# First attention of a vision tower: a sixth place for split weights, decays in the output's banks, its end on VectorE; residual rows by transfers

## Chip, core and metric

One core of a Trainium2 chip runs the whole program. The metric is the time of one execution in microseconds (us). Before the change it is 413.68 us, the median of three runs (413.22 to 413.84).

## What is computed

The reference is a small vision tower over 16 images of 96 x 96 pixels. Each image becomes 36 patches and two class tokens, so S = 38 tokens of 256 features, T = 608 tokens in all. Four blocks follow, each of the first three added to the residual stream x:

```
x = tokens(patches) + position
x = x + gated_linear_attention(layernorm(x))    # "first attention": 16 heads of 64, causal decay,
                                                # group norm of the output, sigmoid gate, times Wo
x = x + experts_attention(layernorm(x))         # 8 heads, 8 value and 8 output experts chosen by argmax
x = x + attention_over_images(layernorm(x))     # 16 heads of 16, weights with a low rank part
x = x + expert_choice_mlp(layernorm(x))         # 8 experts, each takes its 9 best tokens of each image
```

In the first attention the score of a pair of tokens is multiplied by `decay = exp(cum_i - cum_j)`, a running sum of gate logits. In the last block each expert picks its top 9 of 38 tokens of an image by softmax probability, runs 256 -> 512 -> 256 with silu, and the results are scattered back, weighted by the probability, and added to x.

## The kernel before

Everything stays on the chip. The residual `h` is held feature by feature (128 partitions x 2 x 608). Weight products that need more than one pass are made of three matmuls, high by high, high by low and low by high (lines 744 to 746): a piece of weights is loaded by a transfer into `raw` (3 places, line 601), ScalarE copies it to its high part `w_hi` (`split`, line 1369), GpSimd subtracts to get the low part `w_lo` (`split`, line 2257). There are five places for split pieces, `n % SPLIT`. Piece n can only be split when the piece that held its place has had its last use (`last_use`); a piece of the first attention is last used when its rows of Wo are multiplied, three rounds later.

The first attention runs in eight rounds, two heads each. Round c has on TensorE: q projections (two halves of 304 tokens), weighted values of round c-1 (`weighted0`, L802), k projections, decays of the two heads (three tiles, L863), the output product of round c-3 (`wo`, written to the four `acc` banks), scores for the large groups (L873), half of the gate projection, scores for the small groups (L873), the other half, and the group norm's sums (L811). ScalarE takes the tanh of q and k (L1410), copies the weighted values (L1426) and squares them (L1431), takes twelve exponentials of the decays (L1443), splits a piece, and takes the tanh of the gates (L1453). VectorE finishes q and k (L1825), scales and reduces the last output (L1799 to L1841), multiplies scores by decays (L1852), gates (L1859), and makes the statistics (L1787 to L1792) and the low half (L1868). GpSimd adds the shift (L2273), makes low parts of weights (L2257) and a power (L2282). `SPLITS0` says in which round each piece is split: 5 in round 1, 6 in 3, 7 in 4, 8 in 5, 9 and 10 in 6, 11 in 7, and GpSimd does the last one after the rounds.

PSUM is a ring of four banks plus the four `acc` banks. The order of the tiles is written out in `psum_order`; a tile waits until the tile four places before it in the ring has been read (`open_tile`). Tiles listed in `IN_ACC` go to the `acc` banks and take no place in the ring.

Behind round 7 come, on TensorE, 5 dummy matmuls (`FILL`), the sums, 4 dummies, the output product of round 5, 5 dummies, that of round 6, and that of round 7 in two halves. For them GpSimd adds one shift (L2286) and makes the low halves of rounds 5 and 6 (L2290), and VectorE scales, gates (L1884 to L1899) and makes the low half of round 7 (L1904).

In the third block, 14 dummy matmuls of 192 columns (`FILL2`, L1142) stand between two groups of `weighted2` (L1111, 76 products, 152 matmuls each), after `open_tile` of all four `pv2` tiles. In the last block VectorE works on six groups of tokens in two instructions each, one for four groups of 114 rows and one for two of 76 (`both`). From the probabilities (`probs_t`, L1209) it finds the top nine (L2190 to L2202), TensorE turns their slots (L1222), VectorE makes one-hot picks (L2208), and TensorE gathers the chosen rows (L1234). `residual(k)` (L1170) turns the residual into rows by 32 matmul calls in four portions of 16 matmul instructions, in the `acc` banks, on which the results are then added; VectorE copies the sum out (L2230). Between gather and experts stands the scatter matrix (L1245). The experts are L1259 (up, `hid`) and L1270 (down, `y`), with silu on ScalarE between (L1663).

Of the kernel before, what the change touches and what calls it, by code (L numbers as in the profile page):

```python
# [55 lines left out]
NX = 20500  # L56
# [20 lines left out]
def psum_order():  # L77
# [119 lines left out]
    add("act", "x_tok", 1)  # L197
    add("dve", "probs_t")
    add("act", "x_tok", 2)
    add("dve", "rank_t")  # L200
    for g in BY_HALF:
        add("dve", "gather", g)
# [62 lines left out]
FILL2 = 14  # L265
SPLITS0 = {0: (), 1: (5,), 2: (), 3: (6,), 4: (7,), 5: (8,), 6: (9, 10), 7: (11,), 8: (), 9: ()}
# [6 lines left out]
def build(nc, io):  # L273
    with ExitStack() as ctx:
# [14 lines left out]
        w_lo = sb("w_lo", [128, SPLIT, PIECE], F32R)  # L289
        act_hl = sb("act_hl", [128, 2, NACT], F32R)  # L290
# [87 lines left out]
        assert cut.at <= NX  # L378
        fro = sb("fro", [128, 16])
# [43 lines left out]
        x_tok = y_tok.rearrange("p b n -> p (b n)")[:, 0:6 * D].rearrange("p (g n) -> p g n", g=6)  # L423
        y_t = cut(KC * B * E3 * CAP, "p (k b e c) -> p k b e c", k=KC, b=B, e=E3)
        scatter_t = cut(T + PAD)
        hid = [cut(4 * B * CAP) for _ in range(2)]
        cut(2 * HT * KC)
        res = pick_space.rearrange("p (k n) -> p k n", k=4)
        top8, next8, ninth = (cut(8) for _ in range(3))
# [6 lines left out]
        w_mlp = [cut(PIECE) for _ in range(3)] + [raw[:, i, :] for i in range(RAW)]  # L436
# [106 lines left out]
        res_done = sem("res_done")  # L543

# [42 lines left out]
        def _(sp):  # L587
# [51 lines left out]
            for m in range(2 * E3):  # L639
                if m == 0:  # L640
                    sp.wait_ge(wo_added, 2)
                elif 3 <= m < 6:
# [13 lines left out]
        def _(pe):  # L656
# [93 lines left out]
            def piece(*name):  # L750

                n = PIECE_NO[name]
                pe.wait_ge(lo_done, n + 1)
                return w_hi[:, n % SPLIT, :], w_lo[:, n % SPLIT, :]
# [58 lines left out]
            for c in range(C0):  # L813
# [51 lines left out]
                if c >= 3:  # L865
                    wo(c - 3).then_inc(wo_mms, 1)
# [296 lines left out]
            def residual(k):  # L1163

                for p in range(2):
                    for kc in range(KC):
                        for t in range(2):
                            b = 4 * k + 2 * p + t
                            at = kc * T + b * S
                            mm(four[k][64 * t:64 * t + 64, D * p + 128 * kc:D * p + 128 * kc + 128],  # L1170
                               h_all[:, at:at + 64], ident, start=(p == 0 and kc == 0), stop=True, skip_group_check=True)
# [47 lines left out]
            mm(p[0:GMAX, 128:256], constb("ident")[0:GMAX, 0:GMAX], constb("other_image")[0:GMAX, :],  # L1219
               start=False, stop=True, skip_group_check=True)  # L1220
# [3 lines left out]
            residual(2)  # L1224
# [1228 lines left out]
```

## Time and profile before

| | |
|---|---|
| median of three runs | 413.68 us (413.22 to 413.84) |
| the profiled execution's own time | 415.8 us |
| its span, first to last instruction | 413.5 us |
| TensorE matmuls busy | 387.8 us (94%) |
| VectorE, ScalarE, GpSimd busy | 281.1, 193.8, 82.5 us |
| mean granted TensorE clock | 0.991 |

The page is one profiled execution, with times from the first instruction on. A row of the timeline gives start, duration, engine, line, operation, what is written and read, how many instructions are merged, and in brackets the idle time before, with what ended it. Where instructions are merged the duration is from the first start to the last end.

### The profile page before, as it was taken

The page shows a single profiled execution, that of the slowest core. Times are in us where ns is not written, and L with a number is a line of the kernel's source. Part 1 is how long each engine was busy: PE and PEld are TensorE (multiplying, and loading weights), DVE is VectorE, ACT ScalarE, POOL GpSimd, SP SyncE. Part 2 cuts the span into 40 slices and gives each one's busy share as a digit, 9 for nine tenths or more (in the row PEclk, how much of TensorE's full clock was granted, in tenths as well). Part 3 has the DMA queues.
Part 4 walks back from the last instruction along what each step waited for, and adds up shares of the span by engine and source line. Part 5 has one row for each costly group of instructions (what it writes and reads, how often), then busy time and mean ns, then how long its engine had stood idle before and what let it go on. Part 6 is the DMA issues. An engine that isn't in the chain of part 4 may idle for free.

```text
span 413.5 us, 8856 instructions
## 1 busy us (share of the span) xinstructions
PE 387.8 (94%) x3524; PEld 338.0 (82%) x3524; DVE 281.1 (68%) x572; ACT 193.8 (47%) x449; POOL 82.5 (20%) x57
## 2 busy tenths in 40 slices
PE   8999889999999789999999999998899979899996
PEld 5677788888888458889989999998895867799993
DVE  0496367857797987769984997799598686540112
ACT  1487676446777447761424354135305553422123
POOL 0344054606663512410000002000000040020000
PEclk9999999999999999999999999999899998999999
DMA  8916210100110010694442366265100000006812
GB/s 292 355 45 204 77 52 0 52 2 26 53 52 28 1 51 8 188 287 136 123 118 81 88 188 183 52 188 205 44 2 0 3 3 5 2 2 197 267 46 101
DMA packets 15401, 39.37 MB, mean 95 GB/s; under 512 B 2617, under 2 KB 3769, under 8 KB 15233
## 3 DMA queue, kind: packets, MB, share of 16 engines
q1 hardware_dynamic: 13776, 37.58, 29.0%
q10 hardware_dynamic: 1584, 1.23, 0.9%
q8 instruction: 28, 0.46, 0.5%
q14 instruction: 13, 0.10, 0.1%
HBM read 37.60 MB, written 1.20 MB: 94 GB/s over the span
## 4 chain that ended last, share of the span: by engine, by line
PE 82%; DVE 8%; ACT 4%; issue 3%; POOL 2%; DVEq 0%; ACTq 0%
PE ring L744 11%; PE ring L745 9%; PE ring L746 9%; PE acc L744 5%; PE acc L745 5%; PE acc L746 5%; PE ring L1259 4%; PE ring L1270 4%; PE ring L734 3%; PE ring L873 2%; PE acc L679 2%; PE ring L802 2%; ACT region_x L1443 2%; PE ring L995 1%; POOL w_lo L2257 1%
## 5 line engine op out<-in xcount | busy, mean ns | idle before, releaser
L744 PE MATMUL ring<-hn_hi,w_hi 128*128 128x304 f32 x256 | 82.0, 320 | 2.0 <-POOL w_lo L2257 1.6
L745 PE MATMUL ring<-hn_lo,w_hi 128*128 128x304 f32 x256 | 77.3, 302 | 0.0
L746 PE MATMUL ring<-hn_hi,w_lo 128*128 128x304 f32 x256 | 76.9, 301 | 0.0
L744 PE MATMUL acc<-act_hl,w_hi 128*128 128x304 f32 x160 | 49.9, 312 | 4.2 <-POOL act_hl L2290 2.4
L744 PEld LDWEIGHTS ring<-hn_hi,w_hi 128*128 128x128 f32 x256 | 48.2, 188 | 6.8 <-POOL w_lo L2257 1.9
L745 PE MATMUL acc<-act_hl,w_hi 128*128 128x304 f32 x160 | 48.7, 305 | 0.0
L746 PE MATMUL acc<-act_hl,w_lo 128*128 128x304 f32 x160 | 48.4, 303 | 0.0
L745 PEld LDWEIGHTS ring<-hn_lo,w_hi 128*128 128x128 f32 x256 | 48.1, 188 | 0.0
L746 PEld LDWEIGHTS ring<-hn_hi,w_lo 128*128 128x128 f32 x256 | 48.2, 188 | 0.0
L2257 POOL TENSOR_TENSOR w_lo<-raw,w_hi 128x1024 fp32r<-128x1024 f32 (+1 forms) x16 | 36.6, 2297 | 43.7 <-ACT w_hi L1369 43.6
L1997 DVE TENSOR_TENSOR act_hl<-region_x 128x1216 fp32r<-128x1216 f32 x32 | 44.8, 1418 | 0.3
L744 PEld LDWEIGHTS acc<-act_hl,w_hi 128*128 128x128 f32 x160 | 30.5, 191 | 6.5 <-issue 5.2
L1369 ACT ACTIVATE w_hi<-raw 128x1024 fp32r<-128x1024 f32 (+1 forms) x30 | 29.8, 1006 | 4.9 <-DMA raw<-in_pieces 4.9
L745 PEld LDWEIGHTS acc<-act_hl,w_hi 128*128 128x128 f32 x160 | 30.5, 191 | 0.0
L746 PEld LDWEIGHTS acc<-act_hl,w_lo 128*128 128x128 f32 x160 | 30.5, 191 | 0.0
L1825 DVE SCALAR_TENSOR_TENSOR region_x<-region_x,ring 128x304 f32<-128x304 f32 x32 | 14.8, 470 | 19.6 <-ACT region_x L1410 19.5
L1968 DVE COPY_PREDICATED region_x<-region_x,ring 128x304 f32<-128x304 int32 x56 | 25.0, 493 | 2.6 <-PE ring L746 2.6
L1508 ACT ACTIVATE region_x<-region_x 114x456 f32<-114x456 f32 (+1 forms) x16 | 7.2, 452 | 40.3 <-DVE region_x L1939 40.3
L2226 DVE COPY region_x<-ring 128x288 f32<-128x288 f32 x8 | 3.7, 458 | 30.8 <-PE ring L1270 30.8
L1443 ACT ACTIVATE region_x<-ring,region_x 114x114 f32<-114x114 f32 (+1 forms) x96 | 23.2, 373 | 0.0
L2282 POOL TENSOR_TENSOR region_x<-region_x,minus_half 128x16 f32<-128x16 f32 x6 | 20.5, 3409 | 8.9 <-DVE region_x L1792 8.9
L1521 ACT ACTIVATE region_x<-region_x 114x114 f32<-114x114 f32 (+1 forms) x48 | 14.7, 369 | 14.1 <-DVE region_x L1950 13.9
(309 smaller groups left out, 771.4 us busy)
## 6 DMA issues: line engine op xcount, KB each, us to landing
raw<-in_pieces SPq DMA_DIRECT2D x26, 512.0 KB, 4.0
region_x<-onehot_rows SPq DMA_DIRECT2D x56, 152.0 KB, 4.0
region_x<-in_mlp SPq DMA_DIRECT2D x9, 512.0 KB, 4.6
raw<-in_mlp SPq DMA_DIRECT2D x7, 512.0 KB, 3.9
region_x<-in_patches SPq DMA_DIRECT2D x6, 288.0 KB, 5.4
csb<-in_csb SPq DMA_DIRECT2D x1, 1514.0 KB, 13.6
raw<-in_pieces SPq DMA_DIRECT2D x4, 256.0 KB, 3.1
out<-region_x SPq DMA_DIRECT2D x4, 256.0 KB, 2.0
```

The lines of the kernel that those rows point to most:

```text
L744: mm(out, w[0][cols_w], x[0][cols_x], start=start, stop=False)
L745: mm(out, w[0][cols_w], x[1][cols_x], start=False, stop=False)
L746: return mm(out, w[1][cols_w], x[0][cols_x], start=False, stop=stop)
L1259: last = mm(p[:, i * n:(i + 1) * n], w_mlp[m % 6][:, at:at + 128], x_in[:, kc, e], start=(kc == 0), stop=(kc == KC - 1))
L1270: last = mm(p[:, mc * n:(mc + 1) * n], w_mlp[m % 6][:, at:at + 128], hid[(e - 1) % 2][:, f * n:(f + 1) * n], start=(f == 0), stop=(f == 3))
L1369: A(w_hi[:, n % SPLIT, 0:width], raw[:, n % RAW, 0:width], ACT.Copy).then_inc(hi_done, 1)
L1443: last = A(decay[i][0:r, x * r:(x + 1) * r], bank("decay", c, i)[0:r, x * r:(x + 1) * r], ACT.Exp, bias=cum[0:r, gi, hd:hd + 1])
L1825: V.scalar_tensor_tensor(dst[:, hf * HT:(hf + 1) * HT], tanh_qk[i], 1.0, bank(name, c, hf)[:, 0:HT], ALU.add, ALU.mult).then_inc(dve_evac, 1)
L1968: V.copy_predicated(vt[:, half], chosen[j % MASKS][:, half].bitcast(I32), data).then_inc(dve_evac, 1)
L1997: V.tensor_tensor(act_hl[:, :, o:o + T], gout_hl, chosen[i % MASKS].unsqueeze(1).to_broadcast([128, 2, T]), ALU.mult).then_inc(masked, 1)
L2257: G.tensor_tensor(w_lo[:, n % SPLIT, 0:width], raw[:, n % RAW, 0:width], w_hi[:, n % SPLIT, 0:width].bitcast(F32), ALU.subtract).then_inc( ...
L2282: G.tensor_tensor(gstd[l % 2], gvar[l % 2], minus_half[:, :], ALU.pow).then_inc(gstd_done, 1)
```

## The change

Five things are changed together.

1. A sixth place for split weights (`sixth`) serves pieces 0 to 9; the space is taken from a weights buffer of the last block, for which a gap elsewhere is used. Splits 6 to 9 are each made one round earlier (10 stays in round 6, now alone), and GpSimd makes the low part of piece 11 inside round 7.
2. The decay tiles of rounds 0 to 2, and the second gate tile of these rounds, go to the `acc` banks, which are not used for the output before round 3.
3. Behind round 7, VectorE makes the low halves of rounds 5 and 6 and adds the last shift, and GpSimd none of it.
4. `residual` is dropped. ScalarE copies the residual's rows from the tiles that hold the tokens as rows anyway (now in `acc`), eight transfers issued by ScalarE in the second expert's turn move them to the output's layout, and VectorE's last operation adds instead of copying. The products no longer accumulate on them.
5. In the last block, VectorE handles the six groups in one instruction each (two added matmuls fill the rows that were not written), the top nine is found directly in PSUM with a reduction for the ninth, the probabilities are copied later and turned in a tile of their own, and dummy matmuls (4 and 6) take residual's place. `FILL2` is 24 instead of 14, and stands behind the opening of the first `pv2` tile alone.

```diff
-NX = 20500
+NX = 20500 - PIECE
...
-    add("dve", "probs_t")
     add("act", "x_tok", 2)
+    add("dve", "probs_t")
     add("dve", "rank_t")
+    add("dve", "value_t")
...
+IN_ACC.update({("decay", c, i): i for c in range(3) for i in range(3)})
+IN_ACC.update({("g0", c, 1): 3 for c in range(3)})
+IN_ACC.update({("x_tok", g): g for g in range(3)})
...
-FILL2 = 14
-SPLITS0 = {0: (), 1: (5,), 2: (), 3: (6,), 4: (7,), 5: (8,), 6: (9, 10), 7: (11,), 8: (), 9: ()}
+FILL2 = 24
+FILL3 = 6
+SPLITS0 = {0: (), 1: (5,), 2: (6,), 3: (7,), 4: (8,), 5: (9,), 6: (10,), 7: (11,), 8: (), 9: ()}
+FIRST_PIECES = 10
+def slot_of(n):
+    return n % (SPLIT + 1) if n < FIRST_PIECES else (n - 1) % SPLIT
...
+                    if 1 <= c < 3:
+                        pe.wait_ge(act_evac, evacuated("g0", c - 1, 1))
...
-            p = [open_tile("pv2", qd) for qd in range(4)]
+            p = [open_tile("pv2", 0)]
             for _ in range(FILL2):
                 mm(p[0][:, 320:512], constb("ident"), constb("select")[:, 0:192], start=True, stop=True)
+            p += [open_tile("pv2", qd) for qd in range(1, 4)]
...
+            for p in (route, meansq):
+                mm(p[:, 4 * RC:6 * RC], constb("ident"), constb("select")[:, 0:2 * RC], start=True, stop=True)
...
-            tokens_of(0)
-            tokens_of(1)
-            residual(0)
+            for g2 in range(3):
+                tokens_of(g2)
+            keep_busy(4, four[3])
...
-            tokens_of(2)
+            keep_busy(FILL3, four[3])
             p = open_tile("rank_t")
-            residual(1)
-            pe.wait_ge(dve_evac, evacuated("probs_t"))
-            mm(p[0:GMAX, 0:128], pt[:, 0:GMAX], ident, start=True, stop=True)
...
-            residual(2)
+            p = open_tile("value_t")
+            pe.wait_ge(dve_evac, evacuated("probs_t"))
+            mm(p[0:GMAX, 0:128], pt[:, 0:GMAX], ident, start=True, stop=True).then_inc(tiles_filled, 1)
...
-            residual(3)
...
+            for g in range(6):
+                r = GRP[g][1]
+                A(h_rows[0:r, g, :], bank("x_tok", g // 2)[0:r, D * (g % 2):D * (g % 2) + D],
+                  ACT.Copy).then_inc(rows_copied, 1)
...
+                if e == 1:
+                    act.wait_ge(rows_copied, 6)
+                    for g in (0, 1, 4):
+                        t0, r = GRP[g]
+                        for i in range(r // S):
...
+                            nc.scalar.dma_start(out_rows[:, b // 2:b // 2 + 5:4, :],
+                                                h_rows[S * i:S * i + S, g:g + step + 1:step, :]).then_inc(rows_moved, 16)
+            act.wait_ge(rows_moved, 16 * B // 2)
...
             group_factors(l - 1)
...
+            low0(l - 2)
             group_moments(l)
+            dve.wait_ge(gn_scaled, l)
+            V.tensor_tensor(o, o, gshift[(l - 1) % 2].unsqueeze(2).to_broadcast([128, B, S]),
+                            ALU.add).then_inc(gn_shifted, 1)
...
+            low0(l - 1)
             for hf in range(2):
                 dve.wait_ge(og_hi_done, l + 1 + hf)
...
-            V.tensor_copy(pt[:, 0:GMAX].rearrange("p (i s) -> p i s", i=3),
-                          p[:, 0:S].unsqueeze(1).to_broadcast([128, 3, S])).then_inc(dve_evac, 1)
-            dve.wait_ge(dve_evac, evacuated("probs_t"))
-            p_be = pt[:, 0:S]
+            p_be = bank("probs_t")[:, 0:S]
...
-            settle(V.max(out=next8, in_=rest8))
-            dve.wait_ge(ninth_set, 1)
-            settle(V.tensor_copy(ninth[:, 0:1], next8[:, 0:1]))
+            settle(V.tensor_reduce(ninth[:, 0:1], rest8, AXX, ALU.max))
...
+            dve.wait_ge(rows_moved, 16 * B // 2)
             for k in range(4):
                 dve.wait_ge(res_filled, k + 1)
-                V.tensor_copy(res[:, k, :], four[k][:, :]).then_inc(res_done, 1)
+                V.tensor_tensor(res[:, k, :], four[k][:, :], res[:, k, :], ALU.add).then_inc(res_done, 1)
```

## Rows read from the trace of the kernel before

**Rows 1.** The page, part 1: busy time, share of the span, instructions of each engine
```profile
PE 387.8 (94%) x3524; PEld 338.0 (82%) x3524; DVE 281.1 (68%) x572; ACT 193.8 (47%) x449; POOL 82.5 (20%) x57
```
**Rows 2.** TensorE's waits, 26 to 150 us: total, times, longest
```profile
PE ring L873 <- ACT region_x L1443: 2.9, 3, 1.0
PE acc L744 <- POOL act_hl L2290: 2.4, 2, 1.9
PE ring L744 <- POOL w_lo L2257: 1.6, 3, 0.5
```
**Rows 3.** Timeline, rounds 1 and 2, TensorE and VectorE
```profile
50.69 0.47 DVE L1825 SCALAR_TENSOR_TENSOR region_x<-region_x,ring 128x304 f32<-128x304 f32 x1 [0.36 <-ACT region_x L1410]
51.78 1.06 PE L873 MATMUL ring<-region_x 64*114 64x114 f32 x16 [0.95 <-ACT region_x L1443]
...
64.83 0.50 PE L873 MATMUL ring<-region_x 64*76 64x76 f32 x8 [0.81 <-DVE region_x L1852]
```
**Rows 4.** Timeline, GpSimd, VectorE and ScalarE, end of round 4 and of round 7
```profile
95.02 2.38 POOL L2257 TENSOR_TENSOR w_lo<-raw,w_hi 128x1024 fp32r<-128x1024 f32 x1 [0.57 <-ACT w_hi L1369]
96.32 1.72 DVE L1859 SCALAR_TENSOR_TENSOR region_x<-region_x 128x608 f32<-128x608 f32 x1
...
129.38 1.10 ACT L1369 ACTIVATE w_hi<-raw 128x1024 fp32r<-128x1024 f32 x1
131.87 0.78 DVE L1859 SCALAR_TENSOR_TENSOR region_x<-region_x 128x608 f32<-128x608 f32 x1
```
**Rows 5.** Timeline behind round 7
```profile
132.78 0.17 DVE L1790 TENSOR_TENSOR region_x<-region_x 128x16 f32<-128x16 f32 x1
...
137.05 1.18 DVE L1790 TENSOR_TENSOR region_x<-region_x 128x16 f32<-128x16 f32 x1
138.16 1.47 POOL L2290 TENSOR_TENSOR act_hl<-region_x,act_hl 128x608 fp32r<-128x608 f32 x1
138.27 1.39 DVE L1791 TENSOR_TENSOR region_x<-region_x 128x16 f32<-128x16 f32 x1
139.77 0.38 PE L744 MATMUL acc<-act_hl,w_hi 128*128 128x304 f32 x1 [1.87 <-POOL act_hl L2290]
...
143.38 3.03 DVE L1904 TENSOR_TENSOR act_hl<-region_x,act_hl 128x304 fp32r<-128x304 f32 x2
```
**Rows 6.** Timeline of TensorE and VectorE, third block
```profile
336.94 1.69 PE L1111 MATMUL acc<-region_x 32*32 32x64 f32 x128 [0.78 <-issue]
340.62 1.81 DVE L2099 STREAM_TRANSPOSE region_x<-region_x 128x640 f32<-128x640 f32 x3 [0.53 <-POOL region_x L2311]
340.91 2.01 PE L1142 MATMUL ring<-csb 128*128 128x192 bf16 x14 [2.28 <-issue]
342.85 2.82 PE L1111 MATMUL ring<-region_x 32*32 32x64 f32 x152
```
**Rows 7.** Windows: length, busy PE, PEld, DVE, ACT, POOL, granted clock, DMA share, GB/s
```profile
132.00:146.00 14.00, 10.14 (x73) 6.96 (x71) 13.16 (x25) 6.12 (x13) 6.89 (x4) 1.00 0.01 2
...
300.00:312.00 12.00, 12.00 (x87) 11.93 (x86) 10.22 (x14) 0.71 (x1) 0.00 (x0) 1.00 0.00 1
...
338.60:345.70 7.10, 4.82 (x169) 4.34 (x167) 4.14 (x11) 1.65 (x5) 2.78 (x4) 0.76 0.02 3
```
**Rows 8.** Timeline of the last block, choice and gather
```profile
356.99 0.27 DVE L2175 TENSOR_TENSOR region_x<-region_x 114x32 f32<-114x32 f32 x2
358.44 0.28 DVE L2190 COPY region_x<-ring 128x114 f32<-128x114 f32 x1 [0.58 <-PE ring L1209]
...
362.25 4.18 PE L1234 MATMUL ring<-region_x 114*128 114x216 f32 x24
366.36 1.10 PE L1170 MATMUL acc<-cst,h 128*64 128x128 f32 x16
```
**Rows 9.** Timeline: ScalarE's issue of a transfer, its work between experts
```profile
5.96 0.62 ACTq L1308 DMA_DIRECT2D lora_ab<-in_lora  x1
...
376.69 0.41 ACT L1663 ACTIVATE region_x<-ring 128x288 f32<-128x288 f32 x1 [2.59 <-PE ring L1259]
```

More of the change, by code:

```diff
@@ L378, in build, with high_of, low_of @@
         assert cut.at <= NX
+        def high_of(n):
+            return sixth[:, 0, :] if slot_of(n) == SPLIT else w_hi[:, slot_of(n), :]
+        def low_of(n):
+            return sixth[:, 1, :] if slot_of(n) == SPLIT else w_lo[:, slot_of(n), :]
         fro = sb("fro", [128, 16])
@@ L426, in build @@
         hid = [cut(4 * B * CAP) for _ in range(2)]
-        cut(2 * HT * KC)
+        third = cut(2 * HT * KC)[:, 0:PIECE]
         res = pick_space.rearrange("p (k n) -> p k n", k=4)
-        top8, next8, ninth = (cut(8) for _ in range(3))
+        top8, ninth = (cut(8) for _ in range(2))
+        cut(8)
         rest8, rest9, taken, slot = (cut(S) for _ in range(4))
@@ L434, in build @@
         x_in = x_space[:, 0:KC * E3 * B * CAP].rearrange("p (k e b c) -> p k e b c", k=KC, e=E3, b=B)
-        w_mlp = [cut(PIECE) for _ in range(3)] + [raw[:, i, :] for i in range(RAW)]
+        w_mlp = [cut(PIECE), cut(PIECE), third] + [raw[:, i, :] for i in range(RAW)]
         assert cut.at <= NX
@@ L753, in piece @@
                 pe.wait_ge(lo_done, n + 1)
[L754 removed]
+                return high_of(n), low_of(n)
             def project2(name, w, at):
@@ L1228, in _ @@
                 t0, r = GRP[g]
-                pe.wait_ge(pick_done, t0 // HT + 1)
+                if t0 < HT:
+                    pe.wait_ge(pick_done, 1)
+                else:
+                    pe.wait_ge(dve_evac, evacuated("rank_t"))
                 p = open_tile("gather", g) if g else first
@@ L1640, in _ @@
             act.wait_ge(shifted3, 1)
-            for r, a, b in ((GMAX, 0, 4), (76, 4, 6)):
-                last = A(pwork[0:r, a:b, :], pwork[0:r, a:b, :], ACT.Exp)
-            last.then_inc(exp3_done, 1)
+            A(pwork[0:GMAX], pwork[0:GMAX], ACT.Exp).then_inc(exp3_done, 1)
             act.wait_ge(offset3_done, 1)
@@ L2147, in _ @@
             dve.wait_ge(ninth_set, 1)
-            for r, a, b in both:
-                last = V.tensor_tensor(offset3[0:r, a:b], mean3[0:r, a:b], mean3[0:r, a:b], ALU.mult)
+            last = V.tensor_tensor(offset3[0:GMAX], mean3[0:GMAX], mean3[0:GMAX], ALU.mult)
             settle(last)
             dve.wait_ge(tiles_filled, filled("meansq3"))
-            for r, a, b in both:
-                last = V.tensor_tensor(var3[0:r, a:b], by_group(bank("meansq3")[0:r], a, b)[:, :, 0],
-                                       offset3[0:r, a:b], ALU.subtract)
+            last = V.tensor_tensor(var3[0:GMAX], by_group(bank("meansq3"))[:, :, 0],
+                                   offset3[0:GMAX], ALU.subtract)
             last.then_inc(dve_evac, 1)
@@ L2166, in _ @@
             last.then_inc(offset3_done, 1)
             dve.wait_ge(exp3_done, 1)
-            for r, a, b in both:
-                last = V.tensor_reduce(psum3[0:r, a:b, 0], pwork[0:r, a:b, :], AXX, ALU.add)
+            last = V.tensor_reduce(psum3[0:GMAX, :, 0], pwork[0:GMAX, :, :], AXX, ALU.add)
             settle(last)
-            for r, a, b in both:
-                last = V.reciprocal(psum3[0:r, a:b, :], psum3[0:r, a:b, :])
+            last = V.reciprocal(psum3[0:GMAX, :, :], psum3[0:GMAX, :, :])
@@ L2210, in _ @@
                                        const("iota")[0:GMAX, :].unsqueeze(1).to_broadcast([GMAX, 64, CAP]), ALU.is_equal)
-                last.then_inc(pick_done, 1)
-            V.tensor_copy(ptt[0:GMAX, 0:128], bank("rank_t")[0:GMAX, 0:128]).then_inc(dve_evac, 1)
+                last.then_inc(*((dve_evac, 1) if hf else (pick_done, 1)))
+            dve.wait_ge(tiles_filled, filled("value_t"))
+            V.tensor_copy(ptt[0:GMAX, 0:128], bank("value_t")[0:GMAX, 0:128]).then_inc(dve_evac, 1)
             for g in BY_HALF:
```

106 lines of the change are left out of this document (48 added, 58 removed).

## The prediction

> **What bounds the kernel now.** I read the page first: TensorE's matmuls are busy for 94% of the span [rows 1], so at most some 26 us can be won by shorter waits, and more only by dropping its work. The view of who waited for whom then says which waits of TensorE stand in the first attention: for the decay exponentials of ScalarE (L1443), for GpSimd's low halves of the output (L2290) and for its low parts of weights (L2257), 2.9, 2.4 and 1.6 us [rows 2]. The timeline gives the place of each. In rounds 0, 1 and 2 the first scores wait 0.95 us, since their bank in the ring is freed only by the exponentials; in round 2 the second scores wait 0.81 us more, for VectorE [rows 3]. In rounds 5, 6 and 7 the first projection waits 0.5 us for the low part of its weights [rows 2]. Behind round 7 the output products wait for a chain on VectorE and GpSimd, and what is to be seen there is that VectorE's tiny operations last 1.18 and 1.39 us where the same shape took 0.17, and end when GpSimd's operations end [rows 5]. In the last block TensorE waits for VectorE's chain of choice, gathers, does 16 matmuls of residual, and goes on [rows 8].
>
> **Rounds.** With the decays in the acc banks, the first scores of rounds 0 to 2 wait for k alone. VectorE has k ready at 50.69 + 0.47 = 51.16, the scores started at 51.78 [rows 3]: 0.55 us less wait in rounds 0 and 1 each. In round 2 I take nothing: the second scores wait for VectorE's chain, which starts from k and does not move, so the wait of 0.81 becomes 1.36 [rows 3]. The added wait for a gate tile of the round before is long met. Sum 1.1 us, bounds 0 and 1.65 (round 2 too).
>
> The splits made one round earlier take away the three waits of rows 2 on the low part: 1.6 us. Behind them VectorE is late next. In round 4 its gating (L1859) lasts 1.72 us where it lasts 0.78 in round 7, since GpSimd's low part runs until 97.40 beside it [rows 4]; every round from 2 to 7 will now have this. Round 2 gets it newly, 0.94 us on VectorE, of which I let 0.25 reach TensorE (q of the next round is read so much late, and k's projection needs its bank). I take 1.6 - 0.25 = 1.35 us, bounds 0.6 (each round gives back some more) and 1.9. The splits themselves are no fewer or more on either engine, and SP's loads of pieces, behind them, come a round earlier too.
>
> **Behind round 7.** GpSimd's low part of piece 11 moves into round 7. ScalarE's half ends at 129.38 + 1.10 = 130.48; with 2.38 us GpSimd is at it until 132.9, and VectorE's gating at 131.87 would end some 0.94 later than it did [rows 4]. The statistics of the last round stand behind it on VectorE's queue. ScalarE loads a table just then, which hides some 0.35 of it, so 0.6 us later is my value (bounds 0 and 0.95). Then VectorE gets three operations of 608 columns, about 0.7 us each at its pace of L1859's 0.78 [rows 4], and loses the long stalls: 1.18 + 1.39 - 2 x 0.17 = 2.2 us in the statistics [rows 5], 0.7 us in one gating behind, and in the two low halves of round 7, together 3.03 us where two operations of 304 columns are about 0.95 by half of 0.78 each with a start [rows 5], 2.1. So VectorE ends 3 x 0.7 + 0.6 - 2.2 - 0.7 - 2.1 = -2.3 us against before, at about 144.1. But TensorE can't follow so far: the low half of round 6 now comes late in VectorE's queue, at 143.4, and behind it stand 24 products of 0.14 us (12.00 / 87, [rows 7]), 3.4 us, where before 12 of them were left when VectorE was done at 146.1. TensorE ends at 143.45 + 3.4 = 146.9 instead of 148.0, and I count 1.0 us, bounds 0 and 2.3. The wait of 1.87 us ahead of round 5's product [rows 5] goes, and one of about 2.0 us ahead of round 6's product comes.
>
> The Trainium skill ("SBUF — State Buffer", Who interferes with whom) has for these stalls that VectorE with two inputs in SBUF and GpSimd reading SBUF take one shared read port in turn, each for a whole instruction. The trace agrees: VectorE's 1.39 us ended at 139.66, GpSimd's operation beside it at 139.63 [rows 5]. The rule also speaks against the change, as GpSimd's piece in round 7 locks out the gating, which is the 0.6 us above.
>
> **FILL2.** Before the 14 dummies TensorE stands idle for 2.28 us and nothing that the profile shows releases it [rows 6]. Ahead of the gap stand exactly 128 matmuls, each with a weight load, that is 256 instructions, and ahead of these stands another gap of 0.78 us of the same kind [rows 6]. I read both as the instruction stream falling behind, so opening fewer tiles ahead doesn't close the gap. The dummies then take 2.01 / 14 = 0.144 us each for 192 columns [rows 6], 1.33 columns a ns, so the clock is at 1.2 GHz, and the mean of 0.76 over 7.1 us [rows 7] says that it was there for 0.24 x 7.1 / 0.5 = 3.4 us. Ten more cost 1.4 us; the stream's next 256 instructions may be what the products wait for anyhow, so the lower bound is 0. I take 0.9 us more.
>
> **Last block.** On the chain of choice, merged instructions save some 0.06 us each at six places (a pair takes 0.27 [rows 8], one small one 0.17 [rows 5], one with all columns in between) and by estimate 0.12 at ScalarE's exponential, less 0.1 us for the two fill matmuls: 0.35. The copy ahead of the top nine goes (0.28 and a step of 0.03, [rows 8]), and one small operation of 0.17 [rows 5] goes at the ninth with its gap: 0.5 together. The copy and its own turned tile now lie beside the picks. The picks start 0.85 us earlier, and the gather, which also stood behind residual's third portion, 0.95 us, at 361.3 instead of 362.25 [rows 8]. The dummies (4 and 6 of about 0.25 us) fit into the waits that residual filled. Residual's last portion, 16 matmuls between gather and scatter, goes: 366.36 to about 367.38, 1.0 us [rows 8]. The other portions cost nothing before, as they lay in waits. Sum 1.95 us, bounds 1.3 and 2.3. GpSimd's weighting of the picks has the 4.18 us of the gather [rows 8] as cover; without it scatter would wait.
>
> ScalarE gets six copies, which lie beside picks and gather, where it has nothing else to do, and eight issues of transfers. An issue took 0.62 us [rows 9], so 5.0 us. They stand behind silu of expert 1, done at 376.69 - 2.59 = 374.1, and the next silu came at 376.69 [rows 9], so that one is done about 379.5 instead of 377.1. Its bank is wanted at about 380.5 by the second half of expert 3. Nothing, with 1 us to spare. The transfers (0.6 MB beside the weights' 512 KB a load) have 25 us until ScalarE waits for them, and VectorE's last sums cost what its copies did.
>
> **Sum.** 1.1 + 1.35 + 1.0 - 0.9 + 1.95 = 4.5 us less. The profiled execution took 415.8 us (span 413.5, 2.3 around it), so 411.3 in its terms; it stands 2.1 above the median of the runs shown, and the same step from 413.68 gives **409.2 us**.
>
> **Rivals.**
> - *Clock falls in the new wait* (0.15). Ahead of round 6's product TensorE now idles 2.0 us behind a few dummies. For: 2.28 us idle were followed by half clock [rows 6, 7]. Against: 1.87 us here were not, the clock of this end was 1.00 throughout [rows 5, 7]. Where it fell, it stayed for 3.4 us [rows 7], which costs 1.7 us of dense products: 410.9 us.
> - *The gap ahead of the dummies closes* (0.12). If it was the opening of the later tiles, dummies run at full clock from 336.94 + 1.69 = 338.63, the second products are bound by VectorE's transposes (to 342.43) and end at about 343.6 instead of 345.67 [rows 6]: 2.0 us won instead of 0.9 lost, 406.3 us. Against: the reader that these tiles wait for (L2085) was done before the gap began. The Trainium skill ("Runtime: NRT & Kernel Launch", Instruction fetch mechanics) says fetch comes in blocks of 256 instructions and is hidden by the issue rate; by the block size the trace agrees (128 matmuls and 128 loads between gaps), by the hiding this rival would be right and the sum 406.3.
> - *VectorE becomes the bound of the rounds* (0.11). The longer gating in every round gives the splits' 1.35 back, and with 0.95 instead of 0.6 behind round 7 that end gives 0.65: 409.2 + 1.35 + 0.35, and with round 1's decays lost likewise 0.55, 411.5 us. Then the early splits don't do what they are for. For: VectorE is at 9.2 of 9.2 us available between k and the next q by my count.
> - *ScalarE's issues stall the experts* (0.07), the other side. The eight issues are followed by a silu that must be done by 380.5. The stall is 8x - 6.0 us, none up to x = 0.75 us an issue. These have 76 rows of 1 KB, with strides, where the issue in rows 9 had whole rows. It decides from x = 1.31 us, where all 4.5 us are gone; at 1.5 it is 6.0 us: 415.2 us.
>
> **Numbers.** Forecast 0.55, rivals as given. The range reaches from 406.6 (the closed gap, or the upper bounds of two terms) to 411.6 (clock and VectorE rivals inside) and leaves out the issues and some of either end. A measurement of this kernel tells about 0.2%, 0.8 us, from no change. All but the last rival are faster by more: faster 0.90, within 0.04 (where the rivals meet), slower 0.06.
>
> **What would show it.** Right: no wait on w_lo in rounds 5 to 7; scores of rounds 0 and 1 waiting some 0.4 us, round 2's second ones over 1.2; VectorE's gating near 1.7 us in each round from 2 to 7; no GpSimd between round 7 and the norm, L1790 and L1791 at 0.17 us, a wait of about 2 us ahead of round 6's product; a gap without a releaser within or before the dummies of the third block; expert matmuls 1.9 us nearer to the end of the third block than before, without waits. Wrong: full clock through the third block, silus waited for in expert 3, a clock fall in the first attention's end.

## The result: slower by 1.8%, and the profile after

| | before | after |
|---|---|---|
| median of five runs each | 413.84 us (413.22 to 414.48) | 421.65 us (419.74 to 422.78) |
| ratio | | 1.018 (1.015 to 1.022) |
| profiled execution, its span | 415.8, 413.5 us | 420.8, 418.8 us |
| TensorE matmuls busy | 387.8 us | 386.1 us |
| mean granted clock | 0.991 | 0.979 |

The forecast was 409.2 us and faster. The page gives the first hint. TensorE is busy 1.7 us less, for only 92% of its span, and a line that cost nothing before stands in the chain that ended last.

The first lines of the page after: busy time, then the shares of the chain by engine, and one of the costliest groups (busy us, mean ns | idle time before it, and what ended it).

```profile
PE 386.1 (92%) x3476; PEld 337.9 (81%) x3482; DVE 278.1 (66%) x563; ACT 194.4 (46%) x454; POOL 76.9 (18%) x54
...
PE 79%; DVE 9%; ACTq 4%; ACT 3%; issue 3%; DMA 1%; POOL 1%; DVEq 0%
...
L1289 PE MATMUL ring<-region_x 128*128 128x144 f32 x96 | 14.0, 301 | 9.5 <-ACT region_x L1696 9.5
```

ACTq is ScalarE's queue of issues, 4% of the span. L1289 is the experts' up product (L1259 before) and L1696 is silu. The chain that ended last, cut to the experts of the kernel after (start, us, what), shows the place:

```profile
367.60 0.41 ACT region_x L1696
368.01 0.40 ACTq L1706
368.42 0.04 issue
368.45 0.65 ACTq L1706
369.10 0.03 issue
369.13 0.65 ACTq L1706
369.78 0.03 issue
369.81 0.64 ACTq L1706
370.45 0.03 issue
370.48 0.88 ACTq L1706
371.35 0.03 issue
371.38 7.76 ACTq L1706
379.14 0.03 issue
379.17 1.72 ACTq L1706
380.89 0.03 issue
380.92 2.39 ACTq L1706
```

These are the eight issues of the residual's transfers. Five take 0.64 to 0.88 us (of the first only the part behind silu is in the chain), nearly what the forecast took. The sixth takes 7.76 us, and the last two 1.72 and 2.39. Together they last 15.70 us, from 367.61 on. TensorE's timeline shows who paid:

```profile
373.28 1.14 PE L1289 MATMUL ring<-region_x 128*128 128x144 f32 x8
383.88 2.29 PE L1289 MATMUL ring<-region_x 128*128 128x144 f32 x8 [9.45 <-ACT region_x L1696]
385.96 2.73 PE L1300 MATMUL ring<-region_x,raw 128*128 128x144 f32 x16
388.53 2.12 PE L1289 MATMUL ring<-region_x 128*128 128x144 f32 x16
```

TensorE stood 9.45 us, and the first 24 matmuls behind the wait took 4.65 us (383.88 to 388.53). Elsewhere 16 of them take 1.96, so 24 take 2.94: the half clock behind the wait cost 1.7 us more. Two stretches in that wait (busy us of each engine, granted clock, share of the 16 DMA engines, GB/s):

```profile
376.00:380.00 4.00, 0.00 (x0) 0.00 (x0) 0.00 (x0) 0.00 (x0) 0.00 (x0) 0.62 0.53 208
380.00:385.00 5.00, 1.12 (x5) 1.12 (x6) 0.00 (x0) 1.01 (x3) 0.00 (x0) 0.50 0.13 46
```

In the second only the residual's transfers move, but for 18 packets of a weights' load at its start, and what is to be seen is 0.13: as much as two of sixteen engines make, at 46 GB/s.

**Everything ahead of the experts went about as forecast.** TensorE's waits in the first attention after (us in total, times, longest):

```profile
PE acc L777 <- DVE act_hl L1930: 2.1, 1, 2.1
PE ring L909 <- DVE region_x L1870: 1.4, 3, 0.5
PE ring L909 <- DVE region_x L1897: 1.4, 1, 1.4
PE ring L844 <- DVE region_x L1924: 1.2, 1, 1.2
```

The waits on ScalarE's exponentials and on the low part of weights [rows 2] are gone, the first scores wait 0.5 us at most, round 2's second ones 1.4. The wait ahead of round 6's product is there too, 2.1 us. Its place on TensorE, with products at either clock behind it:

```profile
140.17 0.38 PE L777 MATMUL acc<-act_hl,w_hi 128*128 128x304 f32 x1 [2.13 <-DVE act_hl L1930]
140.38 0.30 PE L778 MATMUL acc<-act_hl,w_hi 128*128 128x304 f32 x1
...
142.55 0.46 PE L778 MATMUL acc<-act_hl,w_hi 128*128 128x304 f32 x1
...
144.83 0.31 PE L778 MATMUL acc<-act_hl,w_hi 128*128 128x304 f32 x1
```

From 141.4 to 144.8 they start every 0.25 us instead of every 0.14: the granted clock is 0.5 there, 1.2 GHz instead of 2.4. The third and the last block after:

```profile
335.92 3.79 PE L1178 MATMUL ring<-csb 128*128 128x192 bf16 x24 [2.04 <-issue]
339.65 2.04 PE L1147 MATMUL ring<-region_x 32*32 32x64 f32 x152
341.61 2.65 PE L1193 MATMUL acc<-region_x,small_w 128*128 128x304 f32 x9
...
357.37 4.15 PE L1265 MATMUL ring<-region_x 114*128 114x216 f32 x24 [0.69 <-DVE region_x L2247]
361.36 2.21 PE L1275 MATMUL ring<-cst,region_x 114*72 114x38 f32 x32
363.40 0.86 PE L1289 MATMUL ring<-region_x 128*128 128x144 f32 x5
```

**Where the time is.** I take marks on TensorE in both profiles: first projection, first matmul of the norm behind the first attention, first dummy of the third block, first second product (L1193), first gather, first expert product, end.

| stretch | before | after | difference |
|---|---|---|---|
| start to first projection | 25.83 | 25.14 | -0.7 |
| first attention | 122.36 | 119.98 | -2.4 |
| to the dummies | 192.72 | 190.80 | -1.9 |
| dummies to second products | 4.69 | 5.69 | +1.0 |
| to the gather | 16.65 | 15.76 | -0.9 |
| gather and scatter | 7.23 | 6.03 | -1.2 |
| experts to the end | 44.05 | 55.37 | +11.3 |

The first line isn't the change's: over the profiles of all changed kernels this stretch took 25.1 to 27.8 us. Nor is the third: nothing that TensorE does in it is edited, and in the profile of before the clock fell at 290.2 us, in the one after not. The sum is 5.3 us, 11.3 lost in the experts against 6.1 won ahead of them. 9.45 + 1.7 of the loss are the wait and the half clock behind it. The medians lie 7.8 us apart and not 5.3, since the profiled execution of before is some 2 us above its median, and the one of after 0.9 below.

### The profile page after: what moved, and what is told of

It reads as the page before. It is cut to its first block, busy times and chain, and to the rows that moved or that the text cites. A ratio compares the mean times of both kernels' runs of the same rounds, so it can differ in the third digit from the quotient of the medians.

```text
span 418.8 us, 8768 instructions
## 1 busy us (share of the span) xinstructions
PE 386.1 (92%) x3476; PEld 337.9 (81%) x3482; DVE 278.1 (66%) x563; ACT 194.4 (46%) x454; POOL 76.9 (18%) x54
## 4 chain that ended last, share of the span: by engine, by line
PE 79%; DVE 9%; ACTq 4%; ACT 3%; issue 3%; DMA 1%; POOL 1%; DVEq 0%
PE ring L777 11%; PE ring L778 9%; PE ring L779 9%; PE acc L777 6%; PE acc L778 6%; PE acc L779 6%; ACTq L1706 4%; PE ring L1289 3%; PE ring L1300 3%; PE ring L909 3%; PE ring L767 3%; DVE region_x L1904 2%; PE ring L1031 1%; PE ring L835 1%; PE acc L1318 1%
## 5 line engine op out<-in xcount | busy, mean ns | idle before, releaser
L777 PE MATMUL ring<-hn_hi,w_hi 128*128 128x304 f32 x250 | 79.9, 319 | 0.8 <-DVE region_x L1870 0.5
L778 PE MATMUL ring<-hn_lo,w_hi 128*128 128x304 f32 x250 | 75.5, 302 | 0.0
L779 PE MATMUL ring<-hn_hi,w_lo 128*128 128x304 f32 x250 | 75.1, 301 | 0.0
L777 PEld LDWEIGHTS ring<-hn_hi,w_hi 128*128 128x128 f32 x250 | 47.0, 188 | 5.2 <-issue 1.2
L779 PEld LDWEIGHTS ring<-hn_hi,w_lo 128*128 128x128 f32 x250 | 47.0, 188 | 0.0
L778 PEld LDWEIGHTS ring<-hn_lo,w_hi 128*128 128x128 f32 x250 | 47.0, 188 | 0.0
L2298 POOL TENSOR_TENSOR w_lo<-raw,w_hi 128x1024 fp32r<-128x1024 f32 (+1 forms) x15 | 33.4, 2237 | 28.1 <-ACT w_hi L1400 27.8
L1400 ACT ACTIVATE w_hi<-raw 128x1024 fp32r<-128x1024 f32 (+1 forms) x29 | 28.9, 1002 | 4.6 <-DMA raw<-in_pieces 4.6
L1289 PE MATMUL ring<-region_x 128*128 128x144 f32 x96 | 14.0, 301 | 9.5 <-ACT region_x L1696 9.5
```

The lines of the kernel that those rows point to most:

```text
L777: mm(out, w[0][cols_w], x[0][cols_x], start=start, stop=False)
L778: mm(out, w[0][cols_w], x[1][cols_x], start=False, stop=False)
L779: return mm(out, w[1][cols_w], x[0][cols_x], start=False, stop=stop)
L1289: last = mm(p[:, i * n:(i + 1) * n], w_mlp[m % 6][:, at:at + 128], x_in[:, kc, e], start=(kc == 0), stop=(kc == KC - 1))
L1400: A(high_of(n)[:, 0:width], raw[:, n % RAW, 0:width], ACT.Copy).then_inc(hi_done, 1)
L2298: G.tensor_tensor(low_of(n)[:, 0:width], raw[:, n % RAW, 0:width], high_of(n)[:, 0:width].bitcast(F32), ALU.subtract).then_inc(lo_done, 1)
```

## Experiments

The theory was that the issues stall because each transfer has 38 rows in its slowest dimension and so goes over two DMA engines only; these can't drain the queue, and the sixth issue blocks. The rivals were that such an issue is dear in itself, that the weights' loads starve the residual's packets, and that the loss has another source. Each ratio below is against runs of the kernel before made beside it; their medians were 413.99 us for the first four kernels built (no transfers, one an expert, 48 rows, residual as before), 413.44 for the last four (five and three, late splits, piece 11 behind, combined) and 414.44 for the rest. So medians of different groups compare to no better than 1 us.

**Transfers left out.** The eight issues, the waits for them and the last addition are left out, so the residual is not added (the sums are copied).

```diff
-                if e == 1:
-                    act.wait_ge(rows_copied, 6)
...
-V.tensor_tensor(res[:, k, :], four[k][:, :], res[:, k, :], ALU.add).then_inc(res_done, 1)
+V.tensor_copy(res[:, k, :], four[k][:, :]).then_inc(res_done, 1)
```

> Leaves out the eight transfers and the addition of the residual's rows at the end (the last operation copies), so the output lacks the residual; all else as changed. Theory A (ScalarE is held by the issue of these transfers, all else of the change gains as forecast): no silu waits, expert part 43.9 us as before the change, 413.8 - 4.5 = 409.3 us, and down to 408. Theory B (the change loses elsewhere too, and the transfers cost only part): stays above 412.

Measured: 410.45 us (409.19 to 411.85), ratio 0.992 (0.990 to 0.995). No wait of TensorE on silu, and the experts to the end take 44.04 us, as before (44.05) and not 55.37. The whole loss hangs on the transfers.

**One transfer an expert.**

```diff
-                if e == 1:
+                if e in ROWS_AT:   # {0: [0], 1: [1], ... 7: [7]}
```

> The same eight transfers, one behind the silu of each expert instead of all eight behind that of expert 1. Theory A1 (the issue blocks only when earlier transfers of its queue are still under way; a transfer of 38 rows is carried by two of the sixteen DMA engines, 1.5 us each alone): each issue 0.6 to 0.9 us, no wait of TensorE for silu, 409.3 to 410 us. Theory A2 (an issue of this form is dear by itself, 15.7 / 8 = 1.9 us): issues of 1.9 us, 1.9 of slack for each, little stall but the same sum. Theory A3 (the weights' loads starve them): issues behind loads stay long, several us each, and TensorE waits.

Measured: 410.76 us (409.09 to 412.82), ratio 0.994 (0.992 to 0.997). The same eight transfers, with the same packets. Four of the issues in ScalarE's timeline:

```profile
366.28 0.81 ACTq L1706 DMA_DIRECT2D region_x<-region_x  x1
...
368.24 0.65 ACTq L1706 DMA_DIRECT2D region_x<-region_x  x1
...
372.24 0.64 ACTq L1706 DMA_DIRECT2D region_x<-region_x  x1
...
376.16 0.64 ACTq L1706 DMA_DIRECT2D region_x<-region_x  x1
```

An issue of this shape is not dear in itself: 0.64 us, as [rows 9] had it. What hurt was how many came at once. The transfers still aren't free: in the eight kernels with one an expert the experts' 256 matmuls start over 31.6 to 31.9 us, without them over 31.3. (With 48 rows it is 32.7.) These 0.3 to 0.6 us, in small gaps, stand in no term of the forecast.

**48 rows a transfer.** All eight stay at expert 1, and each moves ten rows more than are used (into unused rows of the output's layout). GpSimd also clears the rows behind the groups once, ahead of ScalarE's copies; that part isn't shown.

```diff
-...(p k q) n", q=2)[64 * t:64 * t + S]
+...(p k q) n", q=2)[64 * t:64 * t + 48]
-...h_rows[S * i:S * i + S, g:g + step + 1:step, :]
+...h_rows[S * i:S * i + 48, g:g + step + 1:step, :]
```

> All eight behind expert 1 again, but each moves 48 rows instead of 38 (ten rows of no use, into rows of the layout that the output does not read; GpSimd sets the rows past the groups once). More bytes and rows. Theory A1 (38 rows are carried by two engines; 48 divide over sixteen): share of the DMA engines while they run far above 0.13, issues 0.6 to 0.9 us each and no long one, 409.5 to 411 us. Theory A2 or A3 (by rows or by contention): issues as long as before or longer, 421 us or more.

Measured: 411.46 us (408.33 to 412.55), ratio 0.994 (0.992 to 0.996). The eight issues in ScalarE's timeline:

```profile
367.97 6.59 ACTq L1708 DMA_DIRECT2D region_x<-region_x  x8
```

TensorE's wait on silu, where it was 9.45 us:

```profile
375.13 1.25 PE L1290 MATMUL ring<-region_x 128*128 128x144 f32 x8 [0.34 <-ACT region_x L1698]
```

With 26% more bytes, 6.59 us instead of 15.70. The Trainium skill ("DMA: Bandwidth & Descriptors", Why a DMA increments its semaphore by 16 and not by 1) says that a transfer uses the largest number of engines up to 16 that divides the sizes of the slowest dimension on both sides. That gives 2 for 38 rows and 16 for 48. The trace agrees: 0.13 of the engines busy with 38 rows alone, and no issue above 1.74 us with 48. Beside its rows of 1 KB a transfer also has packets of 4 bytes, two with 38 rows and sixteen with 48, which fits one for each engine.

**Five at expert 1, three at expert 4.**

```diff
+ROWS_AT = {1: [0, 1, 2, 3, 4], 4: [5, 6, 7]}
```

> The changed kernel with five of the eight transfers issued at expert 1 as in it, and the last three at expert 4 (same 38 rows, same packets). Theory (the issues block only once several transfers stand in the queue, since each goes over two of the sixteen DMA engines): the five take 0.7 us each, 3.5 us together, the silu behind them comes in time for the second half of expert 3 and TensorE waits under 0.5 us there; the three at expert 4 come some 16 us later, when the queue has drained, and take 0.7 us each again; the whole is 410.7 us as with one an expert. Rival (an issue blocks by which transfer it is, the sixth being the first of the last or an odd image): it takes about 7.8 us at expert 4 too, TensorE waits there, and the whole is about 416 us. Second rival (the queue drains more slowly than 16 us): issues at expert 4 take 2 us and more, and the whole is 412 to 414.

Measured: 414.08 us (410.69 to 415.79), ratio 1.002 (0.999 to 1.004). The second rival held: the queue drains more slowly than I had thought. ScalarE's issues and TensorE's waits in its timeline:

```profile
366.33 3.70 ACTq L1706 DMA_DIRECT2D region_x<-region_x  x5
...
379.97 7.72 ACTq L1706 DMA_DIRECT2D region_x<-region_x  x3
```

```profile
377.62 2.23 PE L1290 MATMUL ring<-region_x 128*128 128x144 f32 x16 [1.53 <-DMA region_x<-in_mlp]
...
388.25 1.25 PE L1290 MATMUL ring<-region_x 128*128 128x144 f32 x8 [1.55 <-ACT region_x L1697]
```

Five at once take 0.74 us each. Ten microseconds after they end, three more take 7.72: 0.6, 1.4 and 5.6 in the chain. So it isn't the sixth transfer as such, but what still stands in the queue. The five also cost a wait of their own: a load of weights is late by 1.53 us. Packets in the records of both profiles, counted by start, of ScalarE's queue (78 a transfer: 76 rows of 1 KB and two small ones) and of SyncE's, which loads the weights:

```
from us             366  368  370  372  374  376  378  380  382  384  386  388  390  392  394
after, residual       0   23   53   55   45   21   23   39   87   87   87   87   17    0    0
after, weights       73   71   47  183  103  201   24   18    0    0    0   14  142  149  142
5 and 3, residual     8   60   36   65   21   22   22   23   38   72   23   22   49   88   75
5 and 3, weights    124   18  145  114  194  104  198   74   45  138  142  110   14    0    0
```

Where no weights move, 87 or 88 of the residual's packets start in 2 us; beside weights mostly 21 to 65. So a transfer takes 1.8 us alone and up to 7 us beside the loads. When the fifth issue ended, about 320 packets had been issued and not yet started, in both kernels. The issues that stood ended, their own 78 counted in, when it was 258, 317 and 307 (changed kernel, sixth to eighth) and 288 and 238 (here, seventh and eighth). Eight at once want 624. So over two engines no issue ended with more than about 320 packets ahead, 160 an engine. With 48 rows the eighth issue ended after 0.66 us with 659 ahead, 41 an engine: it is not the number in all that blocks. (Packets ahead are those issued and not yet started.) Where exactly an issue is let through, these counts don't give: the fifth began with about 275 ahead and took 0.9 us, the seventh of the changed kernel began with 257 and took 1.7. What the queue takes was not tried by itself.

**Residual as before.** Part 4 of the change undone: `residual` in four portions, copies and transfers gone.

```diff
-            for g2 in range(3):
-                tokens_of(g2)
-            keep_busy(4, four[3])
+            tokens_of(0)
+            tokens_of(1)
+            residual(0)
...
-                              y_tok[0:72, b, :], start=True, stop=True)
+                              y_tok[0:72, b, :], start=False, stop=True, skip_group_check=True)
```

> Undoes part 4 alone: residual's 32 products return, the rows of tokens go to the ring as before, no copies and no transfers, the rest as changed. Theory A: 413.8 - 4.5 + 1.2 (residual's last portion 1.0, its third 0.2) = 410.5 us, below the kernel before. Theory B: about 414 or more.

Measured: 411.49 us (409.93 to 412.53), ratio 0.994 (0.991 to 0.996). From the second products to the experts it takes 23.30 us, against 21.82 with one transfer an expert and 23.88 before: the part alone is worth 1.5 us there, and part 5 on the chain 0.6 (forecast: 1.0 to 1.1 for part 4 and 0.85 for part 5). In the medians the 0.7 us between the two kernels are within what such a comparison can tell.

The rest stand on the kernel with one transfer an expert.

**14 dummies in the third block again.**

```diff
-FILL2 = 24
+FILL2 = 14
```

> The spread transfers, and FILL2 14 again instead of 24 (the opening order stays as changed). The forecast's term: 0.9 us less than with 24 (ten dummies, 0.144 us each at the lower clock, part of it behind the instruction stream); from the gap's end to the first product of the output projection 4.7 us as in the kernel before, against 5.7 in the changed one. 409.9 us. Rival (24 dummies keep the clock up and pay for themselves): 0 or more time than with 24, 410.8 us or more.

Measured: 410.42 us (408.45 to 413.7), ratio 0.992 (0.988 to 0.995). In TensorE's timeline:

```profile
335.16 1.32 PE L1179 MATMUL ring<-csb 128*128 128x192 bf16 x14 [2.31 <-issue]
336.41 1.61 PE L1148 MATMUL ring<-region_x 32*32 32x64 f32 x113
339.45 0.76 PE L1148 MATMUL ring<-region_x 32*32 32x64 f32 x39 [1.43 <-issue]
```

Here the clock stayed full behind a gap of 2.31 us, and a second gap came after 14 + 113 matmuls. From first dummy to second products it took 4.98 us; with 24 dummies at full clock, in six of seven profiles, 5.54 to 6.42. That is 0.6 to 1.4 for a term of 0.9, and the medians (0.3 us) don't resolve it. The seventh is the next experiment's, 4.35 us: nine dummies more ahead moved the first gap and the second was missing. In the profiles where the clock fell here (before, and five of the changed kernels) the second gap is missing too, and the stretch took 5.5 to 5.8 us with 24 dummies: here the half clock cost nothing that can be seen.

**14 instead of 5 dummies ahead of round 6's product.**

```diff
-FILL = (5, 4, 5)
+FILL = (5, 4, 14)
```

> The spread transfers, and 14 dummies instead of 5 between the output products of rounds 5 and 6, where the changed kernel waits 2.1 us for VectorE. If the clock's fall behind that wait (half clock from 139.6 to 143.0 in the changed kernel's trace) is caused by the idle, it is gone: 24 products in 3.4 us instead of about 5, and 1 to 1.7 us less than with 5: 409.1 to 409.8 us. If the fall has another cause, it stays, and the time is 410.8 us or slightly above.

Measured: 408.86 us (408.45 to 409.47), ratio 0.989 (0.986 to 0.991). The wait in the view of waits:

```profile
PE acc L778 <- DVE act_hl L1930: 0.2, 1, 0.2
```

The clock did not fall there (in the changed kernel it was at half from 141.4 to 144.8 us; the 139.6 to 143.0 above is 1.8 us too early), and the first attention took 118.8 us, as with the wait and no fall. The median alone doesn't show that filling the wait pays: further down, a kernel that keeps the wait of 2.1 us has 409.05.

**Low half of round 6 earlier** (between the two gatings of round 7).

```diff
-            low0(l - 1)
             for hf in range(2):
+                if hf:
+                    low0(l - 1)
```

> The spread transfers, and VectorE makes the low half of round 6 between the two halves of round 7's gating instead of behind both. If it is that place in VectorE's queue that holds TensorE (my sum: done at 143.4, 24 products behind it), the wait of 2.1 us ahead of round 6's product falls to 1.1 and a wait of under 0.5 may stand ahead of the last half; 0.5 to 1.0 us less, more where the clock no longer falls: 409 to 410.3 us. If the bound is VectorE's end, the time is the same, 410.8 us.

Measured: 409.21 us (408.32 to 409.96), ratio 0.990 (0.986 to 0.993). The first attention took 117.7 us instead of 118.7. TensorE's row:

```profile
140.19 0.38 PE L778 MATMUL acc<-act_hl,w_hi 128*128 128x304 f32 x1 [1.18 <-DVE act_hl L1930]
```

So it was that place in VectorE's queue that held TensorE, and not VectorE's end.

**Decays in the ring again** (part 2 undone).

```diff
-IN_ACC.update({("decay", c, i): i for c in range(3) for i in range(3)})
-IN_ACC.update({("g0", c, 1): 3 for c in range(3)})
```

> The spread transfers, and the decays and second gate tiles of rounds 0 to 2 back in the ring (part 2 undone). The forecast's term: 1.1 us more (0.55 in rounds 0 and 1, none in round 2, where the second wait falls back from 1.38 to 0.8 us): 411.9 us. Rival (VectorE's chain gives it all back): 410.8 us, with waits of 0.95 for the scores and shorter ones elsewhere.

Measured: 410.49 us (409.64 to 413.88), ratio 0.993 (0.990 to 0.996). The waits on ScalarE's exponentials are back:

```profile
PE ring L905 <- ACT region_x L1470: 2.8, 3, 0.9
```

The first attention took 119.7 us instead of 118.7, 1.0 for a term of 1.1. The median doesn't resolve it.

**Splits as late as before.**

```diff
-SPLITS0 = {0: (), 1: (5,), 2: (6,), 3: (7,), 4: (8,), 5: (9,), 6: (10,), 7: (11,), 8: (), 9: ()}
+SPLITS0 = {0: (), 1: (5,), 2: (), 3: (6,), 4: (7,), 5: (8,), 6: (9, 10), 7: (11,), 8: (), 9: ()}
```

> The kernel with one transfer an expert (e2), and the splits of pieces 6 to 9 back in the rounds in which the kernel before made them (the sixth place is still there). Theory (the term of 1.35 us is right): the waits of TensorE on the low part of its weights come back, about 0.5 us in each of rounds 5, 6 and 7, and VectorE's long gating goes from rounds 2 to 6; from the first products to the last output product of the first attention it takes about 120.0 us instead of e2's 118.7, and the whole 412.0 us instead of 410.7. Rival (VectorE bounds the rounds anyway, the rival of the prediction): 118.7 us there and 410.7 in all, within 0.5, since the gating's extra 0.9 us a round gives back what the missing waits bring.

Measured: 411.89 us (409.24 to 414.07), ratio 0.996 (0.994 to 0.999), against 0.994 with early ones. The waits on the low part of weights are back:

```profile
PE ring L778 <- POOL w_lo L2298: 1.5, 3, 0.5
```

The first attention took 121.5 us with a fall of the clock at its end. The four other kernels that had the early splits and such a fall took 120.0 to 120.25, so the splits are worth 1.4 (forecast 1.35).

**GpSimd's piece 11 behind the last gating.**

```diff
                 for n in SPLITS0[c]:
+                    if c == C0 - 1:
+                        pool.wait_ge(og_last_done, 2)
                     split(n)
```

> e2's kernel, with GpSimd's low part of piece 11 held back in round 7 until VectorE has done its last gating. Theory (the term of 0.6 us is right, and the end is then bound by TensorE's products): VectorE's gating of round 7 takes 0.8 us instead of 1.65, the statistics come 0.6 to 0.9 us earlier, the wait ahead of round 6's product shrinks from 2.1 to about 1.4 us, and the whole is 0.6 us shorter, about 410.1. Rival (the read port moves the cost on): GpSimd's 2.4 us now lie beside the small operations of the statistics, one of which takes over 1 us instead of 0.17, and the whole stays at 410.7 or is up to 0.8 us longer.

Measured: 409.05 us (408.21 to 409.79), ratio 0.990 (0.987 to 0.992). VectorE's gating of round 7, and the wait on TensorE:

```profile
129.49 0.78 DVE L1904 SCALAR_TENSOR_TENSOR region_x<-region_x 128x608 f32<-128x608 f32 x1
```

```profile
140.50 0.38 PE L778 MATMUL acc<-act_hl,w_hi 128*128 128x304 f32 x1 [2.13 <-DVE act_hl L1930]
```

The gating takes 0.78 instead of 1.71 us, the small operations stay at 0.18, and the first attention takes 118.05 us instead of 118.7: 0.65 for a term of 0.6. But the wait did not shrink. TensorE's sums hang on the same chain and came earlier by as much, so wait and all moved as one.

**Combined**: one transfer an expert, the low half early, `FILL = (5, 4, 10)`.

> The version that the experiments point to: one transfer an expert (e2), the low half of round 6 between the two halves of round 7's last gating (e7), and 10 instead of 5 dummies ahead of round 6's product (of e6's 14, as the wait to be filled is shorter by 0.9 us). Theory (the end of the first attention is bound by that one wait, and the clock falls follow from idle time there): no wait ahead of round 6's product, no fall of the clock in this end, 117.7 us from the first products to the last output product, and 408.0 to 408.8 us in all, ratio 0.986 to 0.988. Rival (e6 and e7 gained only by where the clock happened to fall): 410 to 411 as e2.

Measured: median 408.12 us (406.69 to 411.99, six runs) against 413.44 (23 runs), ratio 0.989 (0.985 to 0.992). There is no wait ahead of round 6's product in its profile, and the first attention took 117.6 us. (The profiled execution is the slowest of the six; the clock fell in it at 287.5 and at 338.7 us.) It is faster than before by 1.1%, and its median is the lowest of all; the intervals don't part it from the kernel with 14 dummies or from the one with piece 11 behind the gating.

## Why the prediction was wrong

**The step that failed** is the one on ScalarE's issues: "An issue took 0.62 us [rows 9], so 5.0 us", and from it "Nothing, with 1 us to spare." The one row had one transfer in an empty queue. Eight at once took 15.70 us, 1.96 each, beyond the 1.31 from which the rival decides. The rival's own formula, 8x - 6.0, gives 9.7 us; the wait was 9.45. So the path to the loss was written down, with a chance of 0.07; what was wrong was the size of x. The text had even counted the transfers' bytes "beside the weights' 512 KB a load", but only against the deadline for landing, which held (the last packet started at 390.4 us). That the queue in between has an end was not asked. What was in hand for it were the 38 rows, from which the rule quoted above gives two engines.

**The clock rival happened as well**, at the place that it names; its price came from the third block. In the changed kernel's profile the clock fell behind the wait for round 6's product. Of the ten profiled executions with that wait of 2.1 us, it fell within the first attention's end in five, and there this stretch took 120.0 to 120.25 us (121.5 with late splits), in the others 118.05 to 119.7; alike but for the fall, means of 120.07 and 118.70, that is 1.4 us (forecast 1.7). In the three kernels in which the wait was 0.2 or 1.2 us or gone it did not fall. That fits the wait as its cause but doesn't show it: where half fall anyway, three in a row without one come by luck once in eight. "Against: 1.87 us here were not [followed by half clock]" was one execution, and such a fall comes and goes between executions that are alike up to there. The fall behind the 9.45 us cost 1.7 more.

**The other terms**, by stretches that run with runs compared at like clock: decays 1.0 (forecast 1.1), splits 1.4 (1.35), all of the first attention 3.6 without a fall (3.45), dummies 1.0 lost between before and after, 0.6 to 1.4 at full clock (0.9; the 0.144 us a dummy that it is worked out from is a mean of both levels, as the clock fell only 0.5 us behind the first), last block 2.1 (1.95; the sum is right partly by luck, as its part for residual came out at 1.5 and the rest at 0.6). Part 3 was not undone by itself; of the 3.6, 1.2 are left for it (1.0). The gap ahead of the dummies stayed, so that rival is out. VectorE's gating does take 1.6 to 1.7 us in rounds 2 to 5 and 7 (in round 6, against the forecast, 0.78), and still the splits kept their value, so VectorE as the bound of the rounds is out too.

**Left open.** With the stall gone and nothing else changed (no transfers, one an expert, 48 rows) the medians are 2.5 to 3.5 us below before, not 4.5. The falls at the end of the first attention account for some 0.7 of the difference on average (half of 1.4), and where the transfers are still made they cost 0.3 to 0.6. Near the end of the third block the clock fell in 5 of 13 profiles of changed kernels, and at 286 to 288 us in two, without a pattern that I can name; how much of the rest that is, wasn't tried. Nor was issuing the eight transfers from an engine for which TensorE doesn't wait.

## What to carry to other kernels

The time of an issue is that of an empty queue; before several transfers are issued together, count their packets, see how many DMA engines the shape gets, and ask how long the engine that issues them may stand. A compute engine that other engines wait for should issue one transfer at a time between its operations, or transfers whose slowest dimension goes over all sixteen engines. When a rival is a formula with a threshold, its chance should follow from how little the price under it rests on: here one row of another shape.

## What the runs showed of the hardware

- ScalarE itself stands in a DMA issue when much is left to drain: one issue took 7.76 us with about 320 packets ahead of it on two engines, where the same one took 0.64 with about 100.
- Two queues on the same DMA engines: the residual's packets of 1 KB went at 44 a us alone, and mostly at 10 to 33 beside loads of weights. With five such transfers at once a 512 KB load of weights came late as well, and TensorE waited 1.53 us for it.
- Gaps without a releaser, of 0.3 to 2.3 us, stand between runs of about 128 pairs of small matmul and weight load. Further matmuls ahead of them move their place, as 14 + 113 and, in the kernel with one transfer an expert, 24 + 103 matmuls behind one gap ended in the next, and they are not filled by dummies.
- 2.1 us without a matmul were followed by half clock in five of ten profiled executions of kernels that are nearly alike up to there; the stretch then takes 1.4 us more.
